# Expert tiles by rounded-up counts, with blank tails stored behind each expert's rows

### Which function is being tuned?

```python
# x: (16, 512, 128) f32
x = x + layernorm(mamba_block(layernorm(x)))          # state-space block, per sequence
# mixture of experts, E = 16, top 2 of 16, F = 512, on 8192 tokens
xf = layernorm(x).reshape(-1, 128)
vals, idx = top_k(softmax(xf @ Wr + br), 2)
w = vals / vals.sum(-1)
for e in range(16):
    h = silu(xf @ W1[e]) * (xf @ W3[e])               # 128 -> 512
    y = layernorm(h @ W2[e]) * gamma[e] + beta[e]     # 512 -> 128
    out += combine[:, e] * y                          # weight w where e was chosen, else 0
x = x + layernorm(out)
```

### What was edited?

The rows of every expert now go into ceil(count / 128) tiles, in the order of the experts, and the left-over blank tiles come last; there are still 143. What stands behind an expert's last row must be blank, so once the final counts are known SyncE and ScalarE store 128 blank rows behind each region, eight stores each, at addresses read from `tail_at`, and the loads of rows wait for them. The store of blank rows ahead of each region at the start, the 16 tail entries of the table and GpSimd's wait for all earlier indirect stores at tile 127 are gone. The wait for gamma and beta moves ahead of the first tile, and 40 warming matmuls stand where 22 stood.

```diff
-            eng.dma_start(slots_d[0:BLANK, :].rearrange("(e r) d -> e r d", e=NE)[:, 0:P, :].rearrange("e (p r) d -> p e (r d)", r=8),
-                          blank[:, :].rearrange("p (o f) -> p o f", o=1).broadcast_to([P // 8, NE, 8 * ROW])).then_inc(blank_stored, 16)
...
+        def store_tail(eng, e):
+            row = eng.value_load(tail_at[0:1, e:e + 1], min_val=0, max_val=BLANK - P)
+            eng.dma_start(slots_d[bass.ds(row, P), :].rearrange("(p r) d -> p (r d)", r=8), blank[:, :]).then_inc(tails_stored, 16)
...
             store_x1(15)
 
+            eng.wait_ge(tail_ready, 1)
+            for e in range(0, NE, 2):
+                store_tail(eng, e)
             eng.wait_ge(x1_stored, 16 * NS)
...
-            eng.wait_ge(blank_stored, 32)
+            eng.wait_ge(tails_stored, 16 * NE)
+            eng.wait_ge(blank_stored, 16)
             for p in range(2):
                 eng.wait_ge(sent[p], NS // 2 * 2 * NT4 * 16)
-            eng.wait_ge(table_ready, 2)
+            eng.wait_ge(table_ready, 1)
...
                 eng.wait_ge(yo_ready, j + 1)
                 eng.wait_ge(id_ready, j + 1)
-                if j == NFULL:
-
-                    for k in range(4):
-                        eng.wait_ge(stored[k], len(range(k, NFULL, 4)) * 16)
...
             eng.nop().then_inc(stage1_act, 1)
 
+            eng.wait_ge(tail_ready, 1)
+            for e in range(1, NE, 2):
+                store_tail(eng, e)
             for q in (stage1_pe, stage1_dve, stage1_pool, stage1_sp):
                 eng.wait_ge(q, 1)
-            eng.wait_ge(table_ready, 2)
+            eng.wait_ge(gb_loaded, 32)
+            eng.wait_ge(table_ready, 1)
...
                 eng.wait_ge(e_loaded, 16 * 6)
-                eng.tensor_scalar(running[:, :], running[:, :], float(P), None, ALU.add).then_inc(lower_ready, 1)
...
                 eng.tensor_tensor(running[:, :], running[:, :], pB[:, 0, TOTAL:TOTAL + NE], ALU.add).then_inc(rank_read, 1)
+                if s == NS - 1:
+                    eng.wait_ge(rank_read, NS)
+                    eng.tensor_scalar(tail_at[:, :], running[:, :], slot_no[:, 0:1], None, ALU.add).then_inc(tail_ready, 1)
...
-            r.step(eng.tensor_scalar(count_i[:, :], count_i[:, :], -P - 1, 0, ALU.add, ALU.max))
+            r.step(eng.tensor_scalar(count_i[:, :], count_i[:, :], P - 1, None, ALU.add))
...
-            eng.tensor_scalar(slot_cols[:, 2:4], slot_cols[:, 2:4], float(P), float(BLANK), ALU.add, ALU.min).then_inc(cols_ready, 1)
+            eng.tensor_scalar(slot_cols[:, 2:4], slot_cols[:, 2:4], float(BLANK), None, ALU.min).then_inc(cols_ready, 1)
             eng.wait_ge(cols_mm, 1)
-            r.step(eng.tensor_copy(slot_table[:, :], pA[0:1, 0, :]))
-            eng.tensor_copy(slot_table[0:1, NFULL:NSLOT], iota_es[0:1, :]).then_inc(table_ready, 1)
-            eng.tensor_scalar(slot_table[0:1, TABLE_ROW + NFULL:TABLE_ROW + NSLOT], running[0:1, :], float(-P), None, ALU.add).then_inc(table_ready, 1)
+            eng.tensor_copy(slot_table[:, :], pA[0:1, 0, :]).then_inc(table_ready, 1)
             for q in (stage1_pe, stage1_act, stage1_pool, stage1_sp):
                 eng.wait_ge(q, 1)
+            eng.wait_ge(gb_loaded, 32)
...
             i.then_inc(cols_mm, 1)
-            keep_warm(22)
+            keep_warm(40)
...
-            eng.wait_ge(table_ready, 2)
+            eng.wait_ge(table_ready, 1)
```

More of the change, by code:

```diff
@@ L95, in sandwich @@
     NSLOT = (2 * NTOKENS + NE * (P - 1)) // P
-    NFULL = NSLOT - NE
     NG = NTOK // NT4
@@ L102, in sandwich @@
     chosen_d = nc.dram_tensor("chosen_scratch", [2 * NTOKENS, D], fp32).ap()
-    assert NSLOT <= 2 * P and NFULL >= (2 * NTOKENS - 1) // P and BLANK + P < NOWHERE
+    assert NSLOT <= 2 * P and BLANK + P < NOWHERE
     ctx = ExitStack()
@@ L138, in sandwich @@
         ones_e = sb("ones_e", [P, NE])
+        tail_at = sb("tail_at", [P, NE], i32)
         past = sb("past", [P, 2, NE])
@@ L335, in sandwich @@
         stage1_sp = sem("stage1_sp")
-        tables = sem("tables")
+        tables, tail_ready, tails_stored = sem("tables"), sem("tail_ready"), sem("tails_stored")
         cols_ready, cols_mm, table_ready = sem("cols_ready"), sem("cols_mm"), sem("table_ready")
@@ L1007, in weighed_beta @@
                 e = eng.value_load(slot_table[0:1, j:j + 1], min_val=0, max_val=NE - 1)
-                if not j:
-                    eng.wait_ge(gb_loaded, 32)
                 wait_past(eng, yo_ready, j - 3)
```

### What did one profiled run look like?

One profiled execution on the slowest core, in us unless ns is written; L12 is line 12 of the kernel. 1 busy time (PEld: TensorE's weight loads), 2 busy tenths in 40 slices (PEclk: granted clock), 3 DMA queues, 4 the chain that ended last, 5 costly groups with the idle time before them and its releaser, 6 DMA issues.

```text
span 959.9 us, 26435 instructions
## 1 busy us (share of the span) xinstructions
PE 930.1 (97%) x7141; PEld 823.4 (86%) x7141; DVE 724.7 (75%) x2526; ACT 687.9 (72%) x1355; POOL 620.9 (65%) x814
## 2 busy tenths in 40 slices
PE   8999999999999999998979999999999999999995
PEld 5777877888878778888869999999999999999962
DVE  2379999999999998898834677676776777777747
ACT  3777787777887877775217778787877877777626
POOL 2445677777787777676563566666666666566647
PEclk9999999999999999999989999999999999999998
DMA  4041332121111111011676111111111111111176
GB/s 137 12 57 34 92 97 77 53 83 57 56 54 54 50 45 41 21 43 45 229 310 216 48 52 49 49 52 46 52 49 49 52 46 53 44 46 40 30 281 252
DMA packets 52015, 75.77 MB, mean 79 GB/s; under 512 B 10768, under 2 KB 30352, under 8 KB 51232
## 3 DMA queue, kind: packets, MB, share of 16 engines
q1 hardware_dynamic: 41648, 55.14, 19.0%
q0 software_dynamic: 8672, 17.45, 5.6%
q10 hardware_dynamic: 1552, 1.48, 0.5%
HBM read 47.09 MB, written 27.41 MB: 78 GB/s over the span
## 4 chain that ended last, share of the span: by engine, by line
PE 76%; DVE 8%; POOL 5%; issue 5%; DMA 3%; another core or an unknown queue 1%; ACT 1%; SPq 0%; POOLq 0%; DVEq 0%; ACTq 0%
PE pA L1662 11%; PE pR L2103 11%; PE pA L2103 11%; PE pB L2111 5%; PE pY L2111 5%; PE pY L1776 4%; PE pB L1688 3%; PE pB L1822 3%; PE pA L1677 3%; PE pY L1812 3%; PE pY L1795 2%; POOL chosen_scratch L696 2%; PE pY L1744 2%; PE pR L1760 2%; DMA got<-slots_scratch 2%
## 5 line engine op out<-in xcount | busy, mean ns | idle before, releaser
L696 POOL DMA_INDIRECT chosen_scratch<-yo,got_id x143 | 148.1, 1035 | 94.7 <-issue 88.9
L1022 ACT ACTIVATE stage<-w_sb 128x1024 f32 x143 | 151.2, 1057 | 53.7 <-issue 53.7
L1540 DVE TENSOR_TENSOR hidT<-pR,sil 128x512 f32<-128x512 f32 x143 | 98.9, 692 | 79.1 <-ACT sil L1017 67.0
L606 POOL DMA_INDIRECT slots_scratch<-xrow,send_at x128 | 134.3, 1049 | 34.3 <-issue 31.1
L2103 PE MATMUL pA<-xsT,stage 128*128 128x128 f32 x1144 | 151.3, 275 | 0.4 <-ACT xsT L1004 0.4
L2103 PE MATMUL pR<-xsT,stage 128*128 128x128 f32 x1144 | 151.1, 275 | 0.0
L2103 PEld LDWEIGHTS pA<-xsT,stage 128*128 128x128 f32 x1144 | 139.2, 192 | 0.7 <-ACT xsT L1004 0.6
L2103 PEld LDWEIGHTS pR<-xsT,stage 128*128 128x128 f32 x1144 | 139.1, 192 | 0.0
L1662 PE MATMUL pA<-xn,taps 128*128 128x512 f32 x256 | 129.8, 593 | 1.0 <-ACT xn L761 1.0
L682 POOL TENSOR_TENSOR ers<-eve,neg_half 128x1 f32<-128x1 f32 x143 | 81.5, 570 | 51.2 <-DVE eve L1554 34.5
L1017 ACT ACTIVATE sil<-pA 128x512 f32<-128x512 f32 x143 | 85.3, 596 | 24.1 <-PE pA L2103 14.3
(11 more groups left out here) (235 smaller groups left out, 2098.1 us busy)
## 6 DMA issues: line engine op xcount, KB each, us to landing
got<-slots_scratch SPq DMA_DIRECT2D x143, 65.0 KB, 1.8
w_sb<-chosen_scratch SPq DMA_DIRECT2D x16, 512.0 KB, 5.4
w_sb<-in_w_dram SPq DMA_DIRECT2D x1, 6144.0 KB
xin<-in_x_dram SPq DMA_DIRECT2D x16, 256.0 KB
xr<-in_x_dram SPq DMA_DIRECT2D x16, 256.0 KB
x_scratch<-x SPq DMA_DIRECT2D x16, 256.0 KB
w_sb<-in_w_dram SPq DMA_DIRECT2D x4, 1024.0 KB, 7.7
fx<-x_scratch SPq DMA_DIRECT2D x1, 4096.0 KB
```

Of the source, the lines that this page charges most:

```text
L606: eng.indirect_dma_start(slots_d, bass.IndirectOffsetOnAxis(ap=send_at[:, s % 2, k, t:t + 1], axis=0), xrow[:, s % 2, k, t, :], None).then ...
L696: eng.indirect_dma_start(chosen_d, bass.IndirectOffsetOnAxis(ap=got_id[:, j % NGOT:j % NGOT + 1], axis=0), yo[:, q, :], None, bounds_check ...
L1022: eng.activation(stage[:, j % NSTAGE, :, :].rearrange("p k f -> p (k f)"), w13_sb[:, bass.ds(e, 1), :, :].rearrange("p o k f -> p (o k f)" ...
L1540: eng.tensor_tensor(hidT[:, p, :], pR[:, p, :], sil[:, p, :], ALU.mult).then_inc(hid_ready, 1)
```

### What were the times without the change?

| | before |
|---|---|
| time, median of 3 | 961.71 us |
| profiled execution | 961.71 us, span 959.9 us |
| TensorE matmul busy | 930.1 us (97%) |
| VectorE busy | 724.7 us (75%) |
| ScalarE busy | 687.9 us (72%) |
| GpSimd busy | 620.9 us (65%) |
| chain that ended last | PE 76%, DVE 8%, POOL 5%, issue 5%, DMA 3% |
| mean granted TensorE clock | 0.991 of full speed |

### What was expected?

TensorE was taken to bound the expert part, 143 tiles at about 2.8 us each. Sum: 961.7 + 2.0 (warming) + 0.5 (busier queue) - 0.5 (blank end) = 963.7 us, range 959.8 to 967.5.

### Did it help?

Slower: a run takes 0.72% more time than it did.

| | before | after |
|---|---|---|
| time, median of 5 | 962.31 us | 968.43 us (967.34 to 970.88) |
| ratio | | 1.0072, 95% interval 1.0052 to 1.0091 |
| profiled execution | 961.71 us, span 959.9 us | 968.34 us, span 966.5 us |

The account below looks back on a forecast made before the run.

Parts of the forecast that it names:

- Extra warming ahead of the first tile, +2.0 us: Ahead of the first tile: 18 more warming matmuls start it 3.6 us later, tile 8's wait absorbs 1.6; +2.0 us.
- an old wait: At the first tile before the change: TensorE, done warming at 507.10, waits only 0.42 us for the tile's rows.
- a wait at tile 8: At tile 8 before the change: TensorE waits 1.63 us for rows behind the 4 MB load of x1.
- Eight issues on each of two queues are done before the scatters land: Sixteen tail stores, 1 MB, on busy queues: issued before the scatters land; their landing costs the row loads about 1 us.
- The delay would hide behind the warming: At the handover: the about 1 us that the tail stores' landing costs the row loads is hidden behind the warming.
- 0.5 us for a busier queue: A term of the sum: 0.5 us added for a busier queue.
- Blank tiles at the end, -0.5 us: Last two tiles now blank: indirect store taken as 0.54 us against 1.03 for a full one, about -0.5 us.
- No gain from the wait at tile 127: Removing GpSimd's 2 us wait for all stores at tile 127 gives nothing; TensorE is over 90% busy there.
- none from the shorter table chain: The table chain ahead of the tiles loses two small operations, hidden behind the warming.
- The early 1 MB store gone, 0 to -0.5 us: The early 1 MB of blank rows leaves a queue that is not waited for: 0 to -0.5 us.

Follow-up runs that it names:

- after, gamma/beta later: The changed kernel with the loads of gamma and beta moved from behind the last expert weights to behind the first eight row loads; 978.83 us, one execution.

### Why was the prediction wrong?

The forecast was 963.7 us, range 959.8 to 967.5, slower the likeliest; it is slower, by 6.1 us in the medians (ratio 1.0072, 1.0052 to 1.0091), and outside the range.

The main cause is two delays of the first tile that add up. The stretch from the last update of the experts' counts to the end (below: behind the last count) is 5.3 us longer in the changed kernel. The sixteen stores of blank rows at addresses read from `tail_at` (below: tail stores), put alone into the kernel before, make it 2.7 us longer (ratio 1.0029); 40 warming matmuls in place of 22, put alone into it, make it 2.4 us longer (ratio 1.0037).

- **Extra warming ahead of the first tile, +2.0 us: right.** The prediction took 36 records at 0.112 us for 4.0 us, less 0.4 of an old wait, less 1.6 of a wait at tile 8: +2.0 us. Put in alone they cost 2.4 us, and the wait at tile 8 was gone. In the changed kernel they took 3.9 us (first tile at 25.56 us behind the last count with 40, 21.70 with 22).
- **"Eight issues on each of two queues are done before the scatters land", their landing about 1 us, hidden behind the warming: wrong.** This step failed. A store took about 2 us to issue, not the 1 us that the row loads take (8.1 us for eight): 15.5 us for SyncE's eight, the last at 508.1 us, 5.2 us behind the end of GpSimd's last scatter instruction (502.9). Counted from the last count, the first row load went 4.2 us later. With the tail stores alone TensorE waited 0.99 us for the first rows and 1.84 us for those of tile 8.
- **The delay would hide behind the warming: wrong as well, though not by the rows.** In the changed kernel the late row loads did hide: the first went at 511.0 us and landed 1.8 us later, 3.2 us before the first tile started (515.98). What did not hide is what the stores took from the warming itself. The prediction saw that the warming matmuls ran slowly before 503.4 us, but priced the tail stores as if they took nothing from TensorE. It is a stretch in which the instruction queues crawl together. Starts of instructions counted in the traces, 7 to 14 us behind the last count:

```
                        TensorE, both  ScalarE  SyncE  all engines
before                  39             1        3      47
after                   12             12       11     39
before, tail stores     14             13       13     44
before, small tails     11             11       11     39
before, fixed stores    40             1        2      47
before, 40 warming      47             1        4      57
after, 22 warming       14             13       14     45
after, gamma/beta later 15             18       14     51
```

  ("Small tails" are stores of 8 rows in place of 128, "fixed stores" sixteen stores of the same bytes at fixed addresses.) All engines together start 39 to 57 instructions in these 7 us, 6 to 8 per microsecond, whoever asks; with the last eight scatters held back TensorE's matmuls and weight loads alone reached 20 per microsecond. A tail store is six of them (load of the address, register operations, a check, the issue), so SyncE's and ScalarE's took TensorE's share: its records fell from 39 to 12. Before, 21 warming records had got through in the crawl. After, it was the eight records of the table alone, so all 80 warming records came behind it, the first 30 or so at a granted clock of 0.50 (11 matmuls in 2 us against 20 at 1.00). The first tile starts 7.1 us later than before (25.56 us behind the last count against 18.43): 3.9 us are the extra warming, and 3.3 us are there with 22 warming matmuls too (21.70). The wait at tile 8 that went gives about 1.6 us back. Warming and stores were thus priced one by one, and one as the other's cover, where they stood in line.
- **0.5 us for a busier queue: mis-sized.** It stood for the tail stores' whole effect; put in alone they cost 2.7 us.
- **Blank tiles at the end, -0.5 us: wrong.** The 0.54 us taken for the price of a blank tile's store was the part of a store that lay on the chain, not its length. No indirect store, blank or full, took under 0.98 us (median 1.03), and the stretch from tile 8 to the end is 430.1 us in both kernels.
- **No gain from the wait at tile 127, none from the shorter table chain: right**, by the same 430.1 us, and because VectorE, after its part of the chain, waited 10 us for the matmuls that turn the table (they ended at 504.29 us, in the crawl; it copied the table at 505.03).
- **The early 1 MB store gone, 0 to -0.5 us:** no gain is seen; the first part was 1.3 us longer in the profiled execution, while in five kernels with an unchanged first part it ended between 489.09 and 491.95 us, and in four without the early store between 490.42 and 493.27. So about 1 us of the measured difference (6.1 less 5.3) stays unassigned.

Was it the stores' instructions or their bytes? With one sixteenth of the bytes and the same instructions the first row load was as late (20.0 us behind the last count, 19.6 with all bytes, 16.4 without stores). With the same bytes and one instruction per store, all sixteen were issued within 4.3 us and the load still went at 19.0 us, since the stores landed only at 507.7 us and the scatters beside them at 508.4. These two cost 3.0 and 3.6 us, so either the instructions or the bytes are enough. In the change as made it is the instructions that come last: the last store is issued at 508.1 us and the scatters have landed at 505.1.

### What carries over to other kernels?

A store whose address is read from memory cost its queue six instructions here, and only the last of them is the issue; count them, and price them in the stretch where they will run, by how fast instructions start there, not by the same code elsewhere in the kernel. Where an engine shows gaps marked "issue", look whether the other engines' queues have them at the same time: then work put on an idle engine isn't free. Do not lengthen a warm-up ahead of work without knowing when that work's data arrives, and compare traces from a common event, not from the start.

### What did the runs show of the hardware?

The crawl, the stretch in which the instruction queues go slowly together, is a surprise. On TensorE it lasts from 495.2 to 503.4 us before and to 504.6 after, and both ends are about 1.6 us behind the end of GpSimd's last scatter instruction (501.8 and 502.9). It isn't the landing of that scatter which ends it: with sixteen stores at fixed addresses the crawl ended at 504.8 us, again 1.6 us behind the instruction (503.25), and the scatter landed at 508.4. Within the crawl instructions of SyncE, ScalarE and TensorE start on a grid of 0.71 us (TensorE after: 495.33, 496.04, 497.47, 498.21 us). SyncE stands on that grid from 492.2 us on in the kernel after, three microseconds ahead of TensorE's first gap. Two-microsecond windows of the kernel after (busy time and records by engine, granted clock, DMA share, GB/s):

```profile
498.00:500.00 2.00, 0.63 (x2) 0.08 (x1) 0.00 (x0) 0.00 (x0) 1.59 (x2) 0.86 0.99 373
500.00:502.00 2.00, 0.59 (x3) 0.16 (x2) 0.00 (x0) 0.00 (x0) 1.39 (x3) 0.50 1.04 234
```

Of the kernel before:

```profile
498.00:500.00 2.00, 1.27 (x8) 1.09 (x6) 0.00 (x0) 0.00 (x0) 1.39 (x3) 0.66 0.54 206
502.00:504.00 2.00, 1.55 (x7) 1.36 (x7) 0.50 (x1) 0.00 (x0) 0.00 (x0) 0.50 0.10 33
```

Of the kernel before with its last eight scatters held back until gamma and beta had landed (at 500.6 us):

```profile
496.00:498.00 2.00, 2.00 (x20) 2.00 (x19) 0.60 (x3) 0.00 (x0) 0.00 (x0) 1.00 0.78 279
```

With the eight scatters held back TensorE starts 20 matmuls in such a window, under 279 GB/s of other traffic, against 7 or 8 before and 2 or 3 with the tail stores. So these scatters are needed for this crawl. Moving the loads of gamma and beta did not end it, and busy DMA engines do not hold it: before, it goes on at a DMA share of 0.10. Little instruction loading goes on then: from 485 to 512 us the DMA rows of both kernels list one packet of it, 0.02 MB. What in the chip limits the starts stays open. The Trainium skill, "NOTIFIC — the notification-queue block", section 7.1, says that the records which engines write about their instructions go through an internal pipeline that holds the engine up rather than lose a record. No run here shows whether that is what happens: every timed execution was recorded.

TensorE's granted clock fell to 0.50 in the crawl, behind gaps between its matmuls, and was 1.00 with the same warming and no gaps. The Trainium skill, "TensorE: Matmul & The Clock Gate", Part 1, gives 1.2 and 2.4 GHz as the two levels; the trace agrees (0.50 and 1.00, and values between them only in windows where it changes).

The early store of blank rows already showed how slowly 1 MB goes into these sixteen regions. It took 12.1 us to land before, with the DMA engines nearly all busy for 102 GB/s:

```profile
60.00:64.00 4.00, 4.00 (x38) 4.00 (x37) 3.93 (x7) 3.38 (x6) 1.84 (x2) 1.00 0.98 102
```

Nearly the same reading came when the same megabyte went out as sixteen stores at fixed addresses:

```profile
504.00:506.00 2.00, 1.58 (x8) 1.57 (x8) 0.92 (x3) 0.00 (x0) 0.00 (x0) 0.50 1.05 102
```

The first of these rows was there to be read ahead of the prediction: beside scatters and the store of x1, the same megabyte gave little reason to expect a landing in about a microsecond.
